# One DMA per stored row of largest values, zero products between the early matmuls, and a new order of all calls, in an eight-core kernel of two transformer layers

### Which function is being tuned?

```python
def _autocorrelation(Q, K, V):            # block 1, "mix": 8 heads of 64, L = 64
    qf, kf = jnp.fft.fft(q, axis=2), jnp.fft.fft(k, axis=2)
    corr = jnp.fft.ifft(qf * jnp.conj(kf), axis=2).real
    w, idx = jax.lax.top_k(corr.transpose(0, 1, 3, 2), 8)      # topk = int(2 * log(64))
    w = jax.nn.softmax(w, axis=-1)
    for i in range(topk):
        g = jnp.minimum(idx[:, :, None, :, i] + pos, L - 1)
        out = out + w[:, :, None, :, i] * jnp.take_along_axis(v, g, axis=2)
...
# block 2, "moe": router -> top 16 of 64 experts, softmax; z = x @ A_w.T, gated, @ B_w.T, * 2
# block 3, "attn": 16 query heads, 4 key/value heads of 96, context rows and own rows;
#                  softmax(q k / sqrt(96)) v @ Wo.T
...
def _L1_ffn_ref(X0, W0, bias0, W1, bias1):   # block 4, "ffn", 512 -> 1792 -> 512
    def _quant_dequant_fp8(x):               # per row and chunk of 128
        amax = jnp.max(jnp.abs(xr), axis=-1, keepdims=True)
        scale = jnp.maximum(amax, 0.0001) / FP8_MAX
        q = (xr / scale).astype(jnp.float8_e4m3fn)
        return (q.astype(jnp.float32) * scale).reshape(M, K)
    W0d = _quant_dequant_fp8(W0.astype(jnp.float32))
    W1d = _quant_dequant_fp8(W1.astype(jnp.float32))
    Xd = _quant_dequant_fp8(X)
    D = jax.nn.gelu(Xd @ W0d.T + bias0.astype(jnp.float32), approximate=False)
    Dd = _quant_dequant_fp8(D.astype(compute_dtype).astype(jnp.float32))
    return (Dd @ W1d.T + bias1.astype(jnp.float32)).astype(compute_dtype)
x = x + jnp.tanh(g_xattn[0]) * _L0_xattn_ref(_layernorm(x), ctx_4096, ctx_4096)
x = x + jnp.tanh(g_ffn[0]) * _L0_ffn_ref(_layernorm(x), A_w, B_w, Wq_w, keys)
x = x + jnp.tanh(g_xattn[1]) * _L1_xattn_ref(_layernorm(x), ctx_4096, Wq, Wk, Wv, Wo)
x = x + jnp.tanh(g_ffn[1]) * _L1_ffn_ref(_layernorm(x), W0, bias0, W1, bias1)
```

### What does the change do?

Three things are changed, and no arithmetic of the result.
- The row of largest values of a unit is stored by one DMA of 128 partitions x 32 values instead of four of 8 x 32; the DRAM buffer has 32 rows per unit instead of 8, and the spread reads the first 8.
- `warm` is called seven more times in the first block and ahead of the second, with 28 products of zeros in all.
- The calls of all five engines' lists stand in a new order. The core of it is shown; the rest of the lists is shuffled in the same manner, with the same calls.

```diff
--- before.py
+++ after.py
...
-        unit_largest = nc.dram_tensor("unit_largest", (KF, 2 * KD, P), F32, kind="Internal").ap()
+        unit_largest = nc.dram_tensor("unit_largest", (KF, BLOCK, P), F32, kind="Internal").ap()
...
                 if u >= RING:
                     dve.wait_ge(prep_scaled, 2 * (u - RING) + 2)
-                    dve.wait_ge(largest_stored[r], 64 * (u // RING))
+                    dve.wait_ge(largest_stored[r], 16 * (u // RING))
...
             def store_largest(sp, u):
                 sp.wait_ge(prep_scale, 4 * u + 4)
-                for b in range(P // BLOCK):
-                    sp.dma_start(unit_largest[u][:, b * BLOCK:(b + 1) * BLOCK],
-                                 u_row[b * BLOCK:b * BLOCK + 2 * KD, u % RING, :]).then_inc(largest_stored[u % RING], 16)
+                sp.dma_start(unit_largest[u].rearrange("k (b c) -> b k c", c=BLOCK),
+                             u_row[:, u % RING, :]).then_inc(largest_stored[u % RING], 16)
 
             def spread_largest(sp, u):
 
-                sp.wait_ge(largest_stored[u % RING], 64 * (u // RING + 1))
+                sp.wait_ge(largest_stored[u % RING], 16 * (u // RING + 1))
                 sp.dma_start(w01[:, :, u, :].bitcast(F32),
-                             unit_largest[u].rearrange("(h k) p -> h (k p)", h=2).unsqueeze(0).broadcast_to([P, 2, D]))\
+                             unit_largest[u][0:2 * KD, :].rearrange("(h k) p -> h (k p)", h=2).unsqueeze(0).broadcast_to([P, 2, D]))\
                   .then_inc(largest_spread[u], 16)
 
             def tokens(sp, t):
...
         @block.sync
         def _(sp):
             load.raw(sp, 0)
+            load.tokens(sp, 0)
+            load.raw(sp, 1)
             load.first_tables(sp)
-            load.raw(sp, 1)
-            load.tokens(sp, 0)
             load.mixed(sp, 0)
             load.tokens(sp, 1)
             load.other_tables(sp)
+            load.mixed(sp, 1)
             load.store_largest(sp, 0)
+            load.router_keys(sp)
+            load.gate_values(sp)
+            load.spread_largest(sp, 0)
             load.raw(sp, 2)
-            load.mixed(sp, 1)
             load.store_largest(sp, 1)
-            load.gate_values(sp)
+            load.experts_a(sp)
+            load.experts_b(sp)
+            load.spread_largest(sp, 1)
+            load.w_kv(sp)
+            load.context(sp, 0)
             load.raw(sp, 3)
-            load.context(sp, 0)
-            load.router_keys(sp)
...
             mix_pe.spectra_k(pe, 1)
             mix_pe.spectrum_q(pe, 1)
             prep.turn(pe, 0)
+            warm(pe, mix_corr_sb, 1, 6, 5)
             mix_pe.correlate(pe, 1)
+            warm(pe, mix_prod, 2 * T, 2, 7)
             mix_pe.turn(pe, 0)
+            warm(pe, mix_prod, 2 * T, 2, 2)
             mix_pe.of_w(pe, 0)
-            prep.turn(pe, 1)
+            warm(pe, mix_prod, 2 * T, 2, 8)
             mix_pe.wide(pe, 0, 1)
             mix_pe.back(pe, 0, 0)
+            mix_pe.wide(pe, 1, 0)
             mix_pe.back(pe, 0, 1)
-            mix_pe.wide(pe, 1, 0)
             mix_pe.turn(pe, 1)
+            warm(pe, mix_prod, 2 * T, 2, 2)
             mix_pe.of_w(pe, 1)
-            attn_pe.of_context(pe, 0, 0)
+            warm(pe, mix_prod, 2 * T, 2, 2)
             moe_pe.turn_x(pe, 0)
+            warm(pe, mix_prod, 2 * T, 2, 2)
+            moe_pe.route(pe, 0)
+            mix_pe.wide(pe, 1, 1)
+            prep.turn(pe, 1)
             mix_pe.back(pe, 1, 0)
-            mix_pe.wide(pe, 1, 1)
-            moe_pe.route(pe, 0)
-            moe_pe.times_a(pe, 0, (0, 1))
-            prep.turn(pe, 2)
             moe_pe.score(pe, 0)
             mix_pe.back(pe, 1, 1)
+            moe_pe.times_a(pe, 0, (0, 1))
             moe_pe.times_a(pe, 0, (2, 3))
+            moe_pe.turn_x(pe, 1)
+            attn_pe.of_context(pe, 0, 0)
+            moe_pe.route(pe, 1)
+            moe_pe.turn_z(pe, 0)
+            moe_pe.score(pe, 1)
+            moe_pe.times_a(pe, 1, (0, 1))
+            moe_pe.times_a(pe, 1, (2, 3))
+            moe_pe.times_b(pe, 0)
+            moe_pe.turn_z(pe, 1)
+            prep.turn(pe, 2)
+            moe_pe.times_b(pe, 1)
+            attn_pe.turn_x(pe, 0)
...
@@ -1449,28 +1454,29 @@
             attn_pe.attend(pe, 1, 2)
             attn_pe.attend(pe, 1, 3)
             attn_pe.attend(pe, 1, 0)
+            ffn_pe.turn_x(pe, 0)
+            ffn_pe.up(pe, 0, 0)
+            prep.turn(pe, 12)
+            ffn_pe.up(pe, 0, 1)
             prep.turn(pe, 13)
+            ffn_pe.up(pe, 0, 2)
             attn_pe.output(pe, 1, 0)
+            ffn_pe.up(pe, 0, 3)
             attn_pe.output(pe, 1, 1)
-            ffn_pe.turn_x(pe, 0)
             attn_pe.output(pe, 1, 2)
-            ffn_pe.up(pe, 0, 0)
-            ffn_pe.up(pe, 0, 1)
-            ffn_pe.up(pe, 0, 2)
-            ffn_pe.up(pe, 0, 3)
             attn_pe.output(pe, 1, 3)
             attn_pe.output(pe, 1, 4)
             attn_pe.output(pe, 1, 5)
             attn_pe.output(pe, 1, 6)
+            ffn_pe.turn_d(pe, 0, 0)
             attn_pe.output(pe, 1, 7)
-            ffn_pe.turn_d(pe, 0, 0)
             attn_pe.output(pe, 1, 8)
             attn_pe.output(pe, 1, 9)
-            ffn_pe.turn_d(pe, 0, 1)
             attn_pe.output(pe, 1, 10)
...
             normalise(dve, "mix", 1, q_n)
+            prep.powers(dve, 1)
             mix_dve.top_find(dve, 0)
+            mix_dve.products(dve, 1)
             mix_dve.top_mark(dve, 0)
-            prep.powers(dve, 1)
-            mix_dve.products(dve, 1)
             mix_dve.top_weigh(dve, 0)
             mix_dve.top_find(dve, 1)
+            prep.scales(dve, 2)
+            prep.added(dve, 1)
+            mix_dve.wide_products(dve, 0, 0)
             mix_dve.top_mark(dve, 1)
-            prep.added(dve, 1)
-            prep.turned(dve, 0)
-            mix_dve.wide_products(dve, 0, 0)
-            prep.scales(dve, 3)
             mix_dve.wide_products(dve, 0, 1)
             mix_dve.top_weigh(dve, 1)
             mix_dve.update(dve, 0)
-            prep.turned(dve, 1)
+            moe_dve.gain(dve)
             moe_dve.lookahead(dve, 0)
             mix_dve.wide_products(dve, 1, 0)
+            prep.turned(dve, 0)
             prep.powers(dve, 2)
+            mix_dve.wide_products(dve, 1, 1)
             prep.added(dve, 2)
-            mix_dve.wide_products(dve, 1, 1)
+            mix_dve.update(dve, 1)
+            prep.turned(dve, 1)
+            moe_dve.lookahead(dve, 1)
+            moe_dve.gate(dve, 0)
+            prep.scales(dve, 3)
+            moe_dve.weigh(dve, 0)
             prep.scales(dve, 4)
...
```

More of the change, by code:

```diff
@@ L1280, in _ @@
             load.store_largest(sp, 3)
-            load.context(sp, 1)
-            load.spread_largest(sp, 3)
-            load.store_largest(sp, 4)
             load.w_q(sp)
             load.raw(sp, 6)
+            load.raw(sp, 7)
+            load.store_largest(sp, 4)
+            load.spread_largest(sp, 3)
             load.store_largest(sp, 5)
-            load.raw(sp, 7)
             load.raw(sp, 8)
+            load.context(sp, 1)
+            load.raw(sp, 9)
             load.store_largest(sp, 6)
+            load.spread_largest(sp, 4)
+            load.store_largest(sp, 7)
             load.spread_largest(sp, 6)
-            load.spread_largest(sp, 4)
+            load.spread_largest(sp, 5)
             load.store_largest(sp, 8)
[L1293 to L1297, removed]
             load.raw(sp, 10)
             load.store_largest(sp, 9)
-            load.store_largest(sp, 7)
+            load.spread_largest(sp, 7)
+            load.spread_largest(sp, 8)
+            load.raw(sp, 11)
+            load.raw(sp, 12)
+            load.w_o(sp)
             load.spread_largest(sp, 9)
-            load.spread_largest(sp, 7)
-            load.w_o(sp)
-            load.raw(sp, 12)
+            load.store_largest(sp, 10)
             load.raw(sp, 13)
-            load.store_largest(sp, 10)
+            load.spread_largest(sp, 10)
+            load.store_largest(sp, 12)
             load.store_largest(sp, 11)
-            load.spread_largest(sp, 10)
+            load.biases(sp)
+            load.spread_largest(sp, 12)
+            load.store_largest(sp, 13)
             load.spread_largest(sp, 11)
-            load.store_largest(sp, 12)
-            load.store_largest(sp, 13)
-            load.spread_largest(sp, 12)
             load.spread_largest(sp, 13)
@@ L1328, in _ @@
             inverse_deviation(pool, "mix", 0)
+            prep.rounded(pool, 0)
             inverse_deviation(pool, "mix", 1)
[L1330 removed]
             prep.rounded(pool, 1)
@@ L1333, in _ @@
             prep.rounded(pool, 2)
+            inverse_deviation(pool, "moe", 1)
             prep.rounded(pool, 3)
-            inverse_deviation(pool, "moe", 1)
             inverse_deviation(pool, "attn", 0)
+            inverse_deviation(pool, "attn", 1)
             prep.rounded(pool, 4)
@@ L1392, in _ @@
-            attn_pe.of_context(pe, 1, 0)
```

(164 more changed lines are left out.)

67 lines of the change are left out of this document (17 added, 50 removed).

### Where does the old version spend its time?

One profiled execution on the slowest core, in us unless ns is written; L12 is line 12 of the kernel. 1 busy time (PEld: TensorE's weight loads), 2 busy tenths in 40 slices (PEclk: granted clock), 3 DMA queues, 4 the chain that ended last, 5 costly groups with the idle time before them and its releaser, 6 DMA issues.

```text
span 197.0 us, 3027 instructions; the slowest of 8 cores (193.6 to 197.0 us)
## 1 busy us (share of the span) xinstructions
PE 173.1 (88%) x931; PEld 111.8 (57%) x931; DVE 154.1 (78%) x353; ACT 121.9 (62%) x378; POOL 37.8 (19%) x39
## 2 busy tenths in 40 slices
PE   7199383989999999999999999799968999999982
PEld 2125270336444499697987999655644455645551
DVE  2778959788997799894899998699873388946981
ACT  2416627525419128666995899997394599437971
POOL 1063004011241144162004443140410000100000
PEclk9859755599999999999999999999996999999999
DMA  6975788953069801767399926260000000000002
GB/s 119 286 201 90 201 215 219 340 151 105 1 208 282 307 7 42 176 168 209 58 159 269 387 95 214 9 205 5 0 2 0 0 0 0 3 0 0 0 2 106
DMA packets 12691, 23.85 MB, mean 121 GB/s; under 512 B 2306, under 2 KB 2563, under 8 KB 12676
## 3 DMA queue, kind: packets, MB, share of 16 engines
q1 hardware_dynamic: 12676, 23.67, 43.6%
HBM read 23.08 MB, written 0.58 MB: 120 GB/s over the span
## 4 chain that ended last, share of the span: by engine, by line
PE 59%; DVE 19%; ACT 12%; issue 4%; DMA 3%; POOL 2%; SPq 0%; ACTq 0%; DVEq 0%; POOLq 0%
PE bank L784 12%; PE bank L734 6%; PE bank L726 5%; PE bank L996 4%; ACT u_scaled L284 4%; PE bank L773 4%; DVE u_largest L269 3%; PE bank L387 3%; DMA u_raw<-in_W 3%; PE bank L740 3%; PE bank L406 2%; PE bank L413 2%; PE bank L559 2%; PE bank L325 2%; DVE u_scaled L307 2%
## 5 line engine op out<-in xcount | busy, mean ns | idle before, releaser
L313 POOL TENSOR_TENSOR u_power<-u_scaled,u_power 128x1024 bf16<-128x1024 f32 x14 | 29.9, 2134 | 76.8 <-DVE u_scaled L307 76.8
L284 ACT ACTIVATE u_scaled<-u_raw,prep_small 128x128 f32<-128x128 bf16 x112 | 34.9, 393 | 10.5 <-DVE prep_small L275 6.8
L784 PE MATMUL bank<-wo,a_o 128*128 128x512 f32 x48 | 24.0, 635 | 2.2 <-ACT a_o L869 2.2
L726 PE MATMUL bank<-a_nT,wqkv 128*128 128x128 f32 x192 | 22.6, 276 | 0.0
L726 PEld LDWEIGHTS bank<-a_nT,wqkv 128*128 128x128 f32 x192 | 22.1, 192 | 0.6 <-issue 0.5
L269 DVE TENSOR_REDUCE u_largest<-u_raw 128x8 f32<-128x1024 bf16 x14 | 17.0, 1212 | 5.2 <-DMA u_raw<-in_W 5.2
L333 DVE SCALAR_TENSOR_TENSOR w<-w,bank 128x1024 fp32r<-128x1024 f32 x14 | 17.0, 1215 | 0.9 <-DMA w<-unit_largest 0.8
L307 DVE TENSOR_TENSOR u_scaled<-u_scaled,u_power 128x1024 f32<-128x1024 f32 x14 | 17.1, 1219 | 0.1
L784 PEld LDWEIGHTS bank<-wo,a_o 128*128 128x128 f32 x48 | 8.7, 196 | 10.0 <-issue 7.7
L1176 PE MATMUL bank<-zeros 128*128 128x512 bf16 x45 | 13.4, 432 | 1.0 <-POOL zeros L1318 1.0
L1134 DVE TENSOR_REDUCE small<-f_act 128x4 f32<-128x512 bf16 (+1 forms) x8 | 4.9, 616 | 10.5 <-ACT f_act L1048 10.5
(11 more groups left out here) (151 smaller groups left out, 342.8 us busy)
## 6 DMA issues: line engine op xcount, KB each, us to landing
w<-unit_largest SPq DMA_DIRECT2D x14, 512.0 KB, 6.2
u_raw<-in_W SPq DMA_DIRECT2D x14, 256.0 KB, 5.4
wqkv<-in_Wqkv SPq DMA_DIRECT2D x1, 3072.0 KB, 14.2
wo<-in_Wo SPq DMA_DIRECT2D x1, 3072.0 KB, 19.1
wqkv<-in_Wqkv SPq DMA_DIRECT2D x1, 1536.0 KB, 9.8
low_a<-in_A SPq DMA_DIRECT2D x1, 1024.0 KB, 15.7
low_b<-in_B SPq DMA_DIRECT2D x1, 1024.0 KB, 18.1
unit_largest<-u_row SPq DMA_DIRECT2D x56, 1.0 KB
```

The lines of the kernel that those rows point to most:

```text
L284: last = act.activation(u_scaled[:, u % SCALED, c, :], u_raw[:, r, c, :], ACT.Copy, scale=u_inv[:, r, c:c + 1])
L313: pool.tensor_tensor(power, u_scaled[:, u % SCALED, :, :], power, ALU.subtract).then_inc(prep_q, 1)
L726: last = pe.matmul(bank[m][:, g * P:(g + 1) * P], wqkv[:, c, block], a_nT[:, t, c, :], start=(c == 0), stop=(c == KD - 1))
L784: last = pe.matmul(bank[4][:, :], a_o[:, k, :, :], wo[:, k, :], start=(k == 0), stop=(k == WO_CHUNKS - 1))
```

### What were the times without the change?

| | us |
|---|---|
| median of 3 runs | 201.37 (199.8 to 201.87) |
| profiled execution, its own time | 199.74 |
| its span, slowest core (0) | 197.0 |
| span of the other cores | 193.6 to 195.8 |
| PE busy, core 0 | 173.1 (88%) |
| VectorE busy | 154.1 (78%) |
| ScalarE busy | 121.9 (62%) |
| GpSimd busy | 37.8 (19%) |

### What happened to the run time?

Change in run time: +9.5%.

The kernel after takes 218.28 us (218.02 to 218.99, 5 runs), the kernel before 201.37 us (199.46 to 201.94, 5 runs): a ratio of 1.0946, 95% interval 1.0885 to 1.1007. It is slower by 17 us, far outside the forecast range.

The account below looks back on a forecast made before the run. Core 0 was taken as bound from 20 to 40 us by a PE, DVE and ACT chain, then by busy PE. Gains 2.5 + 2.5 + 1.5 less 1.5 make 5 us: 196.4 us, range 192.3 to 201.3.

Parts of the forecast that it names:

- a higher clock: First block, 20 to 40 us: zero products win about half of the 5.4 us ceiling, 2.5 us.
- a transpose call moved away: Unit 1's transposes, where PE waits 3.4 us for GpSimd, move behind the first block's next matmuls: about 2.5 us.
- 1.5 us for the products: Cost of 28 products, in places where PE wasn't always idle, and of context matmuls that come later: 1.5 us.
- what the early chain gives back: Time won from the PE, DVE and ACT chain at 20 to 40 us should move PE's whole later list forward.
- The strongest way to the other side: Products outlast the gaps, DVE's new order makes PE wait for units later: 204 us; chance of slower 0.14.
- The start: Spectra of the context wait 4.3 us for a load that stays fifth in its queue: no gain.
- The late step: Last block's first matmuls stand where PE waits 2.2 us for ACT before the output matmuls: 1.5 us.
- The single store: Saves issue slots of a queue that isn't on the chain: 0.

### Why was the prediction wrong?

The forecast was 196.4 us, from gains of 2.5 us by a higher clock, 2.5 us by a transpose call moved away and 1.5 us late in the kernel, less 1.5 us for the products. Measured were 218.28 us against 201.37 us.

**The main cause is a clock level that the sum left out.** From about 58 us on, most pairs of cores run TensorE at a granted clock of 0.81, with one dip to half late in the kernel, and never get the full clock back. It begins while 16 wide fp32 matmuls stand back to back, 7 us at full clock, beside DMA at a share of 0.93 to 0.98, much of it the 3 MB of query weights; the new order put the two together. Cores that kept their clock had a median span of 196.6 us, those that lost it 215.6 us: 19 us, and the slowest core sets the time. That the load has a part in bringing 0.81 about is shown by one moved DMA: with the query weights issued 9 to 11 us later and PE's stream unchanged, 3 of 16 pairs of cores fell to 0.81 instead of 17 of 24 beside it on the same chip. Two of the four runs took 206 and 207 us instead of 218.4 us; the other two, with one and two slow pairs, took 219 and 220 us. That the load suffices together with the wide matmuls is not shown: four of the eight cores of the profiled execution had both, at a DMA share of 0.90 to 1.07, and kept the full clock. In the profiled execution of the kernel before the same load runs at a share of 0.95 to 1.05 beside eight wide matmuls alone, 3.7 us, and 0.81 stays away. The kernel before isn't free of it: in three runs, on two of the chips, pairs of its cores fell as well, and it took 220.7 to 222.4 us. So what the change made worse is how often the clock is lost, in all 11 runs of the new kernel instead of a few of the old one's.

The Trainium skill, "TensorE: Matmul & The Clock Gate", section "Seeing it yourself", describes a peak-current limiter that takes a die to 13/16 of the clock, 81.2%, once three of its cores run dense matmuls, and holds it while the load lasts. The traces agree on the level (0.81 in the windows) and, on two of the three chips of the experiments, on its lasting to the end but for the dip; on the third it came and went while PE was busy. They differ on who falls: here single pairs of cores, such as 6 and 7 alone, with the other pair of the die at a mean of 0.96 and more. The measurement decides. That it is current is not shown here; the runs show only beside which work it begins.

**The step that failed: that what the early chain gives back moves PE's whole later list forward.** It took PE's time after 40 us as fixed, and so had no term for a slower clock there, where the runs showed 19 us. The forecast said that PE is busy nearly all the time there, and that is just the place where its clock is worth most: at 0.81 the same eight matmuls took 4.49 us instead of 3.70 us. The order of the loads was looked at only for the wait at the start and for the issue slots, never for what would run beside them.

**The strongest way to the other side was named wrongly.** It was to be zero products that outlast the gaps, and an order of VectorE's work that keeps TensorE waiting, 204 us. Without the 28 products the new kernel took 220.83 us, no less; with them the old one took 198.72 us beside 200.25 us (ratio 0.9924, 0.9886 to 0.9963). TensorE's longest wait for VectorE is 0.9 us in the new kernel (core 0), where it was 3.4 us.

**The clock of the early stage came back, more than was said.** From 20 to 40 us it is 1.00 instead of 0.62 and 0.53, where half of what the low clock cost was forecast. The products do it: the new kernel without them has 0.58 and 0.74 there. Alone, in the old order, they gave 1.5 us where a gain of 2.5 us less a cost of at most 1.5 us was forecast. The gain and the cost weren't measured apart, so which of the two was mis-sized stays open.

**Up to the end of the attention the gain was there.** The forecast for it was 2.5 us by the clock and 2.5 us by the transposes moved away, less 1.5 us, that is 3.5 us. On the cores that kept clear of 0.81 PE ended the attention's last matmuls 3.6 to 4.9 us earlier, on one of them at 140.1 us instead of 144.7 us; this is for products and order together. The wait of 3.4 us for GpSimd ahead of unit 1's transposes is gone. The start gained nothing, as said: PE still waits 4.3 us for a load there.

**The late step failed in its sign.** The last block's first matmuls were to fill a wait of 2.2 us, worth 1.5 us. But they stand in PE's list ahead of the output matmuls, and what they wait for comes later. They too wait until ScalarE has copied results of the attention out of the memory that the matmuls write to, and ScalarE now spends 1.28 us between these copies on a diagonal for them; their second group waits until ScalarE has made four more such copies and one for them. PE waits 2.8 and 1.2 us, its clock falls to half, and four matmuls behind it take 2.08 us instead of 1.18 us. Of the lead of 4.6 us 0.9 us is left when the next zero products start, and that is the best of the four cores that kept clear of 0.81: on the other three the half clock lasts about 10 us and nothing is left. So even such cores gain nothing, 196.6 us at the median of five runs, where those of the kernel before had 195.9 us on one chip.

**The single store was worth 0, as said.** With four stores put back the new kernel took 218.37 us.

What stays open: why pairs fall in some runs and not in others, whether parting the wide matmuls without opening idle time suffices (the kernel that parted them took 205.3 us with 1 of 16 pairs slow, but half a clock stood in the way), and whether the wide matmuls beside the load bring 0.81 into the old order. The runs meant for the last two were on a chip that shows 0.81 at other places, for 2 to 16 us at a time, and in one of them the wide matmuls ran only after the load.

### What carries over to other kernels?

When a change packs TensorE's work more densely on all cores, ask what big load runs beside its densest wide matmuls, and look at the granted clock of every core: a level between half and full, held to the end, costs more (here 19 us) than all gaps that were filled (4.6 us). Moving either the load or the matmuls made it rarer, but both moves opened waits of their own, and neither brought the new kernel (206 and 205 us at best) below the old one's 200 us: leave the load early enough that nobody waits for it. And a matmul pulled forward into a wait only fills it if all that it waits for, its inputs and the place it writes to, is there first; in an in-order list it otherwise makes the wait longer and lets the clock fall.

### What did the hardware show unexpectedly?

- The granted clock has a level of 0.81 that comes while PE is busy. It falls on pairs of cores (0 and 1, 2 and 3, and so on): 14 of 20, 17 of 24, 18 of 24 and 13 of 16 pairs in the kernels that have the load beside the wide matmuls, 0 of 40 in the old order with zero products, 8 of 108 in the old order as it was.
- Chips differ. On two of them it was held to the end in the profiled executions, with a dip to half where PE idles; on a third it came and went within 2 to 16 us, most often between 70 and 150 us.
- A transfer that none of the running matmuls reads from had to do with PE's clock: the same 16 matmuls had 1.00 on all eight cores of the profiled execution beside a DMA share of at most 0.53. Where it rose to 0.9 and more beside them they fell to 0.81 on four of the eight cores in the first profiled execution of the kernel after, and on six of eight in another.
